# Cross-attention layer in ten software-pipelined iterations: new order tables, with separate ones for the last three

### What is the reference?

```python
# 8 batches, S=512 rows, D=256, 16 heads of 16, FF=1024; x: queries, c: context
q, k, v = x @ Wq + bq, c @ Wk + bk, c @ Wv + bv           # split into heads
scores = where(j < i, q @ k.T / sqrt(16), -1e30)          # strictly causal
attn = softmax(scores); attn[row 0] = 0
x = layer_norm(x + (attn @ v) @ Wo + bo, ln1_g, ln1_b)
out = layer_norm(x + relu(x @ W1 + b1) @ W2 + b2, ln2_g, ln2_b)
```

### What was edited?

FIRST now serves iterations -1 and 0, MAIN 1 to 6, a new table NEXT iteration 7, LAST iteration 8, and a new table END iteration 9. Iteration 7 no longer holds `z0` and `z1` of the seventh batch; in LAST all four `z` of that batch stand in rounds 0 and 1, and the four of the eighth batch stand in END. The wait of a `z` for its hidden tiles now names its own batch. The tables FIRST and MAIN are written anew as well: the same steps, with other orders and slots. Cut to the TensorE tables and the code:

```diff
 MAIN = { "TENSOR": [
-        {0: ["n0", "pv13", "z2"], 1: ["mT"], 2: ["V0"], 3: ["n1", "n2", "pv2"], 4: ["n3", "V1", "n4", "n5", "z3"],
-         5: ["n6", "oT"], 7: ["n7", "pv0", "n8", "K0"], 9: ["Q0", "n9"]},
...
-        {0: ["n0", "n1", "h5", "n2", "h6"], 2: ["pv13", "n3", "h7"], 3: ["pv2", "mT"], 5: ["n4", "n5", "z0"],
-         6: ["n6", "z1", "n7", "n8", "oT"], 8: ["pv0"], 9: ["n9"]},
+        {0: ["z2", "pv13"], 1: ["n0"], 2: ["mT", "n1", "V0", "n2"], 4: ["pv2", "n3", "V1", "n4", "n5", "z3", "n6"],
+         5: ["oT"], 6: ["n7"], 7: ["pv0", "n8", "K0"], 8: ["Q0"], 9: ["n9"]},
...
+        {0: ["n0", "h5"], 1: ["n1", "h6", "n2"], 2: ["n3", "h7", "n4"], 3: ["mT"], 4: ["pv13", "pv2"],
+         5: ["n5", "z0"], 7: ["n6", "n7", "z1", "oT", "n8"], 8: ["pv0"], 9: ["n9"]},
+NEXT = { "TENSOR": [
+        {0: ["z2", "mT"], 1: ["pv13", "n0"], 2: ["n1", "V0", "n2"], 3: ["pv2"],
+         4: ["n3", "V1", "n4", "n5", "z3", "n6"], 6: ["oT", "n7"], 7: ["n8"], 8: ["pv0"], 9: ["n9"]},
...
+        {0: ["pv13", "pv2", "mT"], 2: ["yT0"], 3: ["yT1"], 4: ["h0"], 6: ["h1", "h2"], 7: ["h3", "oT", "pv0"],
+         9: ["h4"]},
+        {0: ["h5"], 1: ["h6"], 2: ["h7"], 4: ["pv13", "pv2", "mT"], 6: ["oT"], 9: ["pv0"]},
 LAST = { "TENSOR": [
-        {0: ["z2", "n0", "n1"], 1: ["pv13", "V0", "n2"], 2: ["pv2"], 3: ["mT", "n3", "V1"], 5: ["z3"],
-         6: ["n4", "n5", "n6", "oT", "K0"], 7: ["n7"], 8: ["Q0", "n8"], 9: ["pv0", "n9"]},
-        {0: ["pv13", "pv2", "n0"], 1: ["K1", "n1"], 2: ["n2", "mT", "Q1", "n3"], 3: ["n4", "AT0", "AT1"],
-         5: ["n5", "n6"], 6: ["n7"], 7: ["aW0", "n8"], 8: ["aW1", "pv0"], 9: ["n9", "oT"]},
...
-        {0: ["h5", "n0"], 1: ["n1", "h6"], 3: ["mT", "n2", "n3"], 5: ["h7", "pv13", "z0", "oT", "n4", "n5"],
-         6: ["pv2"], 7: ["n6", "z1"], 8: ["pv0", "n7"], 9: ["n8", "n9"]},
+        {5: ["pv13"], 6: ["pv2", "z0"], 7: ["oT"]},
+        {1: ["z1"], 2: ["AT0", "AT1"], 6: ["z2", "aW0"], 7: ["aW1"], 9: ["z3"]},
+        {0: ["yT0", "yT1", "h0"], 2: ["h1", "h2"], 8: ["h3"], 9: ["h4"]},
+        {5: ["h5"], 8: ["h6"], 9: ["h7"]},
+END = { "TENSOR": [
+        {0: ["z0", "z1"], 1: ["z2"], 4: ["z3"]},
...
 def plan(rep):
-    return FIRST if rep < 1 else MAIN if rep < BATCHES else LAST
+    if rep < BATCHES - 1:
+        return FIRST if rep < 1 else MAIN
+    return NEXT if rep < BATCHES else LAST if rep == BATCHES else END
...
                 elif name[0] == "z":
                     last = product(dst[:, 0:D], chunks(hid, cols, KF), chunks(w2_s, slice(0, D), KF),
-                                   ready=(lambda f: (whole_lo, 10 * (it - 1) + f + 3)) if k == 0 else None)
+                                   ready=(lambda f: (whole_lo, 10 * (it + batch_of(r, name)) + f + 3)) if k == 0 else None)
```

More of the change, by code:

```diff
@@ L59 @@
     "TENSOR": [
[8 rows of a table removed]
[8 rows of a table added]
     ],
     "SCALAR": [
[4 rows of a table removed]
[4 rows of a table added]
     ],
     "VECTOR": [
[10 rows of a table removed]
+        {
+         0: ["mv2 1", "n0", "n1", "mv2 2", "xhat2 1", "stat2 2", "z2", "xhat2 2", "z3", "mv2 3", "n2", "V0", "V1", "n3", "n4", "n5", "mT", "n6", "xhat2 3", "n7", "stat2 3", "oT", "K0", "n8", "n9", "Q0"]},
+        {
+         0: ["AT0", "stat1 0", "n0", "K1", "aW0", "stat1 1", "mT", "n1", "Q1", "n2", "xhat1 0", "mv1 0", "n3", "AT1", "mv1 1", "n4", "n5", "oT", "n6", "xhat1 1", "n7", "n8", "aW1", "n9"]},
+        {
+         0: ["yT0", "yT1", "n0", "n1", "h0", "n2", "n3", "n4", "oT", "mT", "n5", "n6", "h1", "h2", "h3", "n7", "h4", "n8", "n9"]},
+        {
+         0: ["z0", "n0", "stat2 0", "h5", "n1", "z1", "n2", "mv2 0", "mT", "n3", "h6", "h7", "n4", "n5", "n6", "oT", "xhat2 0", "n7", "stat2 1", "n8", "n9"]},
     ],
     "POOL": [
[5 rows of a table removed]
+        {
[4 rows of a table added]
     ],
@@ L96 @@
     "TENSOR": [
[8 rows of a table removed]
[8 rows of a table added]
     ],
     "SCALAR": [
[4 rows of a table removed]
[4 rows of a table added]
     ],
     "VECTOR": [
[10 rows of a table removed]
+        {
+         0: ["mv2 1", "z2", "stat2 2", "n0", "mv2 2", "xhat2 1", "n1", "n2", "n3", "V0", "mT", "n4", "n5", "V1", "z3", "n6", "stat2 3", "xhat2 2", "n7", "mv2 3", "n8", "oT", "K0", "n9", "Q0"]},
+        {
+         0: ["n0", "xhat2 3", "K1", "mT", "n1", "n2", "Q1", "AT0", "n3", "AT1", "n4", "n5", "oT", "aW0", "n6", "n7", "stat1 0", "aW1", "mv1 0", "stat1 1", "n8", "mv1 1", "n9", "xhat1 0", "xhat1 1"]},
+        {
+         0: ["n0", "n1", "mT", "n2", "yT0", "yT1", "n3", "n4", "h0", "n5", "h1", "n6", "n7", "h2", "n8", "n9", "oT", "h3"]},
+        {
+         0: ["n0", "n1", "h4", "n2", "n3", "h5", "n4", "n5", "h6", "h7", "z0", "stat2 0", "mv2 0", "n6", "n7", "mT", "oT", "z1", "xhat2 0", "n8", "n9", "stat2 1"]},
     ],
     "POOL": [
[L125 to L130, removed]
[5 rows of a table added]
+    ],
+}
+NEXT = {
+    "TENSOR": [
[7 rows of a table added]
+    ],
+    "SCALAR": [
+        {1: ["mT"], 4: ["o"]},
+        {0: ["mT"], 1: ["AT0", "AT1"], 3: ["o"]},
+        {0: ["mT"], 2: ["yT0", "yT1"], 3: ["o"], 4: ["h0"], 5: ["h1", "h2"], 7: ["h3"]},
+        {0: ["h4", "h5"], 2: ["h6"], 3: ["h7"], 4: ["o", "mT"]},
+    ],
+    "VECTOR": [
+        {
+         0: ["mv2 1", "n0", "z2", "stat2 2", "mv2 2", "xhat2 1", "n1", "n2", "V0", "n3", "mT", "n4", "V1", "n5", "z3", "n6", "stat2 3", "xhat2 2", "mv2 3", "n7", "oT", "n8", "n9"]},
+        {
+         0: ["n0", "xhat2 3", "mT", "n1", "n2", "AT0", "n3", "AT1", "n4", "n5", "oT", "aW0", "n6", "n7", "stat1 0", "aW1", "mv1 0", "stat1 1", "n8", "mv1 1", "n9", "xhat1 0", "xhat1 1"]},
+        {0: ["mT", "yT0", "yT1", "h0", "h1", "h2", "oT", "h3"]},
+        {0: ["h4", "h5", "h6", "h7", "oT", "mT"]},
+    ],
+    "POOL": [
[4 rows of a table added]
     ],
@@ L134 @@
     "TENSOR": [
[8 rows of a table removed]
+        {5: ["pv13"], 6: ["pv2", "z0"], 7: ["oT"]},
+        {1: ["z1"], 2: ["AT0", "AT1"], 6: ["z2", "aW0"], 7: ["aW1"], 9: ["z3"]},
+        {0: ["yT0", "yT1", "h0"], 2: ["h1", "h2"], 8: ["h3"], 9: ["h4"]},
+        {5: ["h5"], 8: ["h6"], 9: ["h7"]},
     ],
     "SCALAR": [
[4 rows of a table removed]
+        {0: ["o"]},
+        {0: ["AT0", "AT1"]},
+        {0: ["yT0", "yT1", "h0", "h1", "h2", "h3", "h4"]},
+        {0: ["h5", "h6", "h7"]},
     ],
     "VECTOR": [
[9 rows of a table removed]
+        {0: ["oT", "z0", "stat2 0", "mv2 0"]},
+        {
+         0: ["z1", "AT0", "stat2 1", "xhat2 0", "mv2 1", "AT1", "z2", "xhat2 1", "aW0", "stat1 0", "aW1", "mv1 0", "stat1 1", "mv1 1", "xhat1 0", "stat2 2", "xhat1 1", "z3", "mv2 2", "stat2 3", "mv2 3", "xhat2 2", "xhat2 3"]},
+        {0: ["yT0", "yT1", "h0", "h1", "h2", "h3"]},
+        {0: ["h4", "h5", "h6", "h7"]},
     ],
     "POOL": [
-        {1: ["root2 1"], 3: ["lo c", "out 0"], 6: ["root2 2", "keep 0", "root2 3"],
-         8: ["last K0", "keep 1", "res"], 9: ["last Q0", "out 1", "keep 2", "keep 3"]},
[3 rows of a table removed]
+        {0: ["root2 0"], 5: ["res"]},
+        {0: ["root2 1", "out 0", "root1 0", "root1 1", "root2 2", "root2 3", "out 1"]},
+        {0: ["root1 1", "y"]},
+        {},
+    ],
+}
+END = {
+    "TENSOR": [
+        {0: ["z0", "z1"], 1: ["z2"], 4: ["z3"]},
+        {},
+        {},
+        {},
+    ],
+    "SCALAR": [
+        {},
+        {},
+        {},
+        {},
+    ],
+    "VECTOR": [
+        {
+         0: ["z0", "z1", "stat2 0", "mv2 0", "xhat2 0", "stat2 1", "mv2 1", "z2", "xhat2 1", "stat2 2", "mv2 2", "z3", "stat2 3", "mv2 3", "xhat2 2", "xhat2 3"]},
+        {},
+        {},
+        {},
+    ],
+    "POOL": [
+        {0: ["root2 0", "root2 1", "out 0", "root2 2"], 1: ["out 1"], 6: ["root2 3"]},
+        {},
+        {},
+        {},
     ],
```

### What did one profiled run look like?

The page is one execution under the profiler, slowest core; times in us unless marked ns, Lnnn a source line. Parts: engine busy times, 40 slices in busy tenths (PEclk is TensorE's granted clock), DMA queues, the critical chain, the costliest instruction groups (busy, mean ns, idle before and its releaser), DMA issues.

```text
span 636.3 us, 12290 instructions
## 1 busy us (share of the span) xinstructions
PE 573.2 (90%) x4076; PEld 383.6 (60%) x4076; DVE 458.5 (72%) x1607; ACT 361.1 (57%) x647; POOL 318.5 (50%) x440
## 2 busy tenths in 40 slices
PE   6178979989999999999998999999999998899595
PEld 4015435746765677657765687567775675567475
DVE  2285778876789767986788768976798679645535
ACT  4403746777366854786376745686477734681260
POOL 6732515615485536814593537733692536254623
PEclk9657989999999999999999999999999999999788
DMA  8763454353317413443326312541315331100001
GB/s 261 163 104 62 109 94 77 102 89 51 50 37 167 72 27 72 129 73 50 53 82 137 65 33 54 147 74 32 66 59 96 51 51 51 52 1 18 18 0 34
DMA packets 39007, 47.10 MB, mean 74 GB/s; under 512 B 11168, under 2 KB 22304, under 8 KB 38944
## 3 DMA queue, kind: packets, MB, share of 16 engines
q1 hardware_dynamic: 38944, 46.31, 34.7%
HBM read 16.65 MB, written 4.19 MB: 33 GB/s over the span
## 4 chain that ended last, share of the span: by engine, by line
PE 62%; SPq 15%; DVE 7%; POOL 5%; ACT 4%; DMA 4%; issue 3%; POOLq 0%; DVEq 0%; ACTq 0%
PE scratch L860 36%; SPq L408 14%; PE o_ps L918 9%; PE scores_T L901 7%; PE scores L882 7%; PE scratch L925 3%; DMA qk_stack<-qk_part 2%; DVE scores L716 2%; ACT qk_part L659 1%; POOL c_T_lo L503 1%; DVE rest L784 1%; DVE z L748 1%; ACT qk_part L634 1%; ACT probs L614 1%; DMA qk_stack<-shift 1%
## 5 line engine op out<-in xcount | busy, mean ns | idle before, releaser
L716 DVE CUSTOM_DVE_ANT_0 scores<-scores,mask 128x384 f32<-128x384 f32 (+3 forms) x512 | 239.7, 511 | 63.7 <-PE scores L882 62.9
L614 ACT ACTIVATE probs<-scores_T 128x512 f32<-128x512 f32 x320 | 181.5, 595 | 138.4 <-PE scores_T L901 138.0
L496 POOL TENSOR_SCALAR_AFFINE_SELECT probs<-probs 128x512 f32<-128x512 f32 x128 | 83.7, 664 | 177.5 <-ACT probs L614 177.5
L882 PE MATMUL scores<-qk_stack 96*128 96x384 bf16 (+3 forms) x512 | 119.1, 314 | 28.4 <-DMA qk_stack<-qk_part 21.3
L901 PE MATMUL scores_T<-qk_stack 98*128 98x384 bf16 (+3 forms) x512 | 110.2, 305 | 5.7 <-DMA qk_stack<-shift 4.6
L882 PEld LDWEIGHTS scores<-qk_stack 96*128 96x128 bf16 x512 | 39.6, 99 | 80.7 <-DVE maxima L716 28.2
L918 PE MATMUL o_ps<-probs,v_aug 128*32 128x512 f32 (+3 forms) x1024 | 87.2, 442 | 0.0
L860 PE MATMUL scratch<-w_hi,hid_hi 128*128 128x256 f32 x256 | 74.8, 292 | 0.0
L901 PEld LDWEIGHTS scores_T<-qk_stack 98*128 98x128 bf16 x512 | 40.6, 98 | 53.7 <-issue 27.2
L860 PE MATMUL scratch<-w_lo,hid_hi 128*128 128x256 f32 x256 | 72.3, 282 | 0.0
L860 PE MATMUL scratch<-w_hi,hid_lo 128*128 128x256 f32 x256 | 72.2, 282 | 0.0
(11 more groups left out here) (120 smaller groups left out, 1052.3 us busy)
## 6 DMA issues: line engine op xcount, KB each, us to landing
qk_stack<-qk_part SPq DMA_DIRECT2D x384, 64.0 KB, 2.4
c_in<-in_ctx_T_dram SPq DMA_DIRECT2D x8, 512.0 KB, 4.8
x_in<-in_x_T_dram SPq DMA_DIRECT2D x8, 512.0 KB, 4.1
out_dram<-z SPq DMA_DIRECT2D x16, 256.0 KB, 3.3
y<-in_x_dram SPq DMA_DIRECT2D x7, 512.0 KB, 3.4
probs<-in_L_xattn_W_dram SPq DMA_DIRECT2D x1, 1024.0 KB, 9.9
v_aug<-in_L_xattn_W_dram SPq DMA_DIRECT2D x1, 1024.0 KB, 12.2
qk_stack<-shift SPq DMA_DIRECT2D x64, 4.0 KB, 1.7
```

The lines of the kernel that those rows point to most:

```text
L496: nc.gpsimd.affine_select(out=part, in_=part, compare_op=ALU.is_gt, fill=0.0, base=0, pattern=[[0, GH], [1, P]], channel_multiplier=-1).th ...
L614: nc.scalar.activation(dst, bank, ACT.Exp, scale=SCALE).then_inc(exp_done, 1)
L716: last = nc.vector.tensor_tensor_reduce(bank[:, at:at + w], bank[:, at:at + w], earlier, 1.0, LOWEST, ALU.add, ALU.max, top[:, h, qt:qt + 1])
L882: last = nc.tensor.matmul(bank[:, at:at + w], q_stack[0:STACK, g, h, P * qt:P * qt + P], k_stack[0:STACK, g, h, 0:w], start=True, stop=True)
```

### What were the times without the change?

| | |
|---|---|
| median of 3 runs | 638.48 us |
| time of the profiled execution | 638.06 us |
| span of its trace | 636.3 us |
| mean granted TensorE clock | 0.957 of full speed |
| PE (TensorE matmul) busy | 573.2 us, 90% |
| DVE (VectorE) busy | 458.5 us, 72% |
| ACT (ScalarE) busy | 361.1 us, 57% |
| POOL (GpSimd) busy | 318.5 us, 50% |
| PE in the chain that ended last | 62% |

### What was expected?

TensorE bounds the kernel up to the attention's end, then the eighth batch's closing chain; net -8 us, with the full clock -10.5, 2 us given back: about -8.5 us, 630.0 us, 8 times in 10 between 625.0 and 635.0.

### Did it help?

The edit saved 1.6% of the run time.

The changed kernel takes 628.14 us (627.95 to 629.24, 4 runs), against 638.79 us before (638.4 to 639.15, 4 runs): ratio 0.9837, 95% interval [0.982, 0.9854], 10.65 us less. The profiled execution took 627.98 us, its span is 626.3 us (636.3 before).

A forecast was written before the change was run, and what follows sets the result against it.

The forecast's parts named there:

- The main cause: Before the eighth batch's closing chain: four `z`, 3 us each, leave; one returns before `oT`, three mostly fill the chain's waits.
- The rewritten FIRST and MAIN tables I count as nothing: Steady stretch: with 1.4 of 75 us idle, little is to be gained, though more can be lost; counted as nothing.
- `oT` about 9 us earlier: Ahead of the closing chain: four `z` of 3 us leave, one is put back, so `oT` comes about 9 us earlier.
- gave back 2 us: Seventh iteration: exponentials, masks and `h` evictions less hidden, VectorE and GpSimd interleaving two layer norms; 2 us lost.
- 1 us longer: Closing chain from `oT` to `h0`: waits filled and `aW` shorter, but layer-norm work not covered; counted 1 us longer.
- 2.5 us from a full clock in `h`: Closing chain's `h`: with gaps filled TensorE stays at full clock, saving about 2.5 us lost at granted clock 0.56.
- The way to end slower: Six steady iterations: the new order makes TensorE wait some 2 us more in each, giving about 642 us; slower, chance 0.10.

### Why the prediction came out as it did

The forecast was 630.0 us; 628.14 us were measured. Direction and size were near, but the sum was made up wrongly: the whole 8.5 us was to come from the end of the kernel, and nothing from the rewritten steady tables. The traces, cut at the same events (ScalarE's first `yT` eviction of an iteration), show 10.1 us: 3.2 in five steady periods, 1.6 on the way into iteration 7, and 5.3 from there to the end. That the total came near is in part luck: 4.8 us that were counted as nothing stood in for what the end did not give (5.3 us in place of 8.5).

**The main cause, as forecast.** Four `z` (the products with W2, one for each 128 rows) of the seventh batch (two in iteration 7, two at the head of iteration 8) stood ahead of the eighth batch's closing chain, where TensorE bounds the time; three of them now run in waits of that chain. With the three closing tables alone the kernel took 631.31 us, 8.3 us less than the kernel before beside it, and 6.5 by the stages of its trace (ratio 0.9875, interval [0.9832, 0.9918]). By the traces, the stretch from iteration 7's first `yT` eviction by ScalarE to iteration 8's fell from 50.58 us to 45.01 in the full change, and to 45.00 with the closing tables alone. That the products are hidden was tested: with three of them cut to an eighth, taking about 7.7 us of TensorE work out of the chain, the time from that eviction in iteration 7 to the end was 78.32 us against 78.09. The closing tables also order other steps anew, and the move of the `z` was not tried apart from that. The Trainium skill (Perfetto Trace Analysis, section Optimization Strategy) says that a kernel whose busiest engine changes over time may gain by interleaving those regimes; the trace agrees, by the 5.6 us of this stretch.

**The step that failed: "The rewritten FIRST and MAIN tables I count as nothing: only 1.4 of 75 us are idle in steady state".** With the rewritten steady tables alone the kernel took 636.72 us, 2.9 us less (ratio 0.9948, interval [0.9919, 0.9977]). Over five steady periods the time fell from 350.49 to 347.32 us for the same 2542 matmuls. Only 1.3 us of these 3.2 are idle time (9.1 to 7.8 us); the other 1.9 us went out of "busy" time, 341.39 to 339.53. The lengths came again in two further kernels: 350.63 us with the old steady tables and the new closing ones, 347.69 the other way round. The step took a small idle share for nothing: the 9.1 us idle in these five periods are nearly three times the gain. And "busy" is no pure work: a matmul's span runs on into the next (within a `z`, 0.28 us each at starts 0.12 us apart), and the first start of a new product came 0.20 us ahead of the second with no idle time shown (570.44 and 570.64 us in the kernel before). The Trainium skill (Perfetto Trace Analysis, section Identifying the Most-Contended Engine) says that matmul busy share measures nearness to the roofline badly, because matmuls are pipelined; this case agrees, with busy time falling 1.9 us at unchanged work. Which of the reordered steps does it was not tried.

**`oT` about 9 us earlier: mechanism right, size off.** With three `z` of 3 us less ahead of it, the last `oT` (the transposes of the last attention output, which open the chain) was to come 9 us earlier. Measured from iteration 7's `yT` eviction it came 6.1 us earlier, as the next rows show: the kernel before, then after, each from that eviction to that `oT`; after, the first and last part of the stretch stand ahead of it. Columns: stretch, its length, busy times in us (instructions) of PE, PEld, DVE, ACT and POOL, granted clock, DMA share, GB/s.

```profile
550.36:586.10 35.74, 34.62 (x257) 25.06 (x256) 15.26 (x31) 22.77 (x40) 16.26 (x23) 1.00 0.07 23
```

```profile
545.58:555.58 10.00, 8.22 (x34) 5.49 (x33) 2.73 (x4) 7.84 (x13) 0.64 (x1) 0.83 0.17 53
...
565.58:575.20 9.62, 8.69 (x94) 5.38 (x87) 2.65 (x5) 5.60 (x11) 4.48 (x6) 1.00 0.01 2
545.58:575.20 29.62, 26.91 (x177) 17.25 (x176) 9.71 (x16) 22.64 (x40) 12.23 (x16) 0.94 0.06 19
```

TensorE's idle time rose from 1.1 to 2.7 us, and the granted clock fell to 0.94. The start of `h` in iteration 7 shows both, before and then after (L860 and L906 are the product helper of the two kernels; the bracket is the wait, with what ended it):

```profile
552.67 0.47 PE L860 MATMUL scratch<-x_T_hi,w_hi 128*128 128x512 f32 x1 [0.81 <-DVE x_T_lo L770]
552.98 0.40 PE L860 MATMUL scratch<-x_T_lo,w_hi 128*128 128x512 f32 x1
```

```profile
547.90 0.47 PE L906 MATMUL scratch<-x_T_hi,w_hi 128*128 128x512 f32 x1 [1.48 <-DVE x_T_lo L816]
...
549.55 0.63 PE L906 MATMUL scratch<-x_T_lo,w_hi 128*128 128x512 f32 x1
```

`h` starts 2.3 us behind the eviction in both kernels, but the new table runs ahead of `yT` the attention products that stood in between before (eight matmuls, 0.64 us at 550.69 us). So by the trace it is the new order, and not the missing `z`, that lengthens this wait; behind it some matmuls run at half clock (0.63 us in place of 0.40), and at a granted clock of 0.83 these 10 us lose some 1.7 us (an estimate from these two numbers). The forecast gave back 2 us for exponentials less hidden without `z0` and `z1`. Of that kind is the idle time of the last part, 0.9 us in 9.62, with waits of 0.45 and 0.26 us for exponentials, where TensorE was busy throughout the last 15.74 us before.

**From `oT` to `h`, the head of the closing chain: 1 us longer.** Right: 17.22 us before (586.10 to 603.32), 18.35 after (575.20 to 593.55), with `aW` (the product with Wo) at full clock (2.95 us in place of 4.61) as forecast.

**2.5 us from a full clock in `h` (the first feed-forward product): this did not come.** The forecast estimated this term from 25 matmuls that were busy for 8.31 us, against 52 in 10 us at full clock; these numbers give 3.5 us, part of it in transposes. In the changed kernel the clock was low again in the first nine matmuls of `h` (twelve before), and from `h` to the end the kernel gained 0.3 us (30.43 to 30.12). The wait ahead of `h` grew from 1.57 to 2.56 us. Most of that is the transposes ahead of it, which now took 1.06 us in place of 1.94 and so left the wait longer; from their start to `h` it was 3.51 us before and 3.62 after. By the trace some 0.7 us of the wait come from VectorE's queue, where a step of the moved work stood ahead; ScalarE's eviction stands first, then VectorE's rows:

```profile
591.27 0.77 ACT L699 ACTIVATE x_T_hi<-scratch,b1n_col,g_col 128x512 fp32r<-128x512 f32 x1
```

```profile
592.00 0.81 DVE L794 TENSOR_SCALAR z<-z,mv,rstd 128x256 f32<-128x256 f32 x1 [0.45 <-POOL rstd L561]
592.73 1.81 DVE L816 TENSOR_TENSOR x_T_lo<-whole,x_T_hi 128x512 fp32r<-128x512 f32 x2
```

The first high part of the input of `h` was done at 592.04, but VectorE was in the last layer norm of the seventh batch until 592.81 and began the low part only as that ended. With the waits ahead of `yT` and `h` filled by dead matmuls, whose results nothing reads, `h` ran at full clock, and from iteration 8's `yT` eviction to the end the kernel took 31.86 us in place of 33.08: the term is worth 1.2 us here, and the change did not earn it.

**The way to end slower, 2 us more of waits in each steady iteration.** This did not happen; a period became 0.6 us shorter (3.2 us over five).

### What carries over to other kernels?

Work that any later stage can take belongs in the waits of the drain, where other engines set the pace: here three products, 9 us of TensorE work, cost almost nothing there and kept the clock up for the matmuls behind them. Check what the moved work brings along on the other engines, since its layer norm stood in VectorE's queue ahead of the chain's own step. A high TensorE busy share does not say that reordering gains nothing; compare the length of a period at equal instruction counts instead.

### What did the runs show of the hardware?

In the changed kernel TensorE waited 1.24 us, ran 1.06 us of transposes and waited 2.56 us; the next nine matmuls of 512 columns then started some 0.43 us apart in place of 0.23, at a granted clock of 0.54 from 593.55 to 597.27 us, near the lower of the clock's two levels, 1.2 GHz. With dead bf16 matmuls in these two waits the granted clock was 1.00 from 590 to 600 us.
